# Two weights requested from another queue, turns into one bank, and new orders on every engine

## The chip, the cores and the metric

The kernel runs on all 8 cores of one Trainium2 chip. The batch has 32 items; each core computes 4 of them and shares nothing with the others. The metric is the device time of the slowest core in microseconds. Engines are named as in the profile: PE is TensorE (PEld its weight loads), DVE is VectorE, ACT is ScalarE, POOL is GpSimd, SP is SyncE.

## The reference

Each item is 256 tokens (nodes) of 256 features. A layer of masked attention with 8 heads of 32 features is followed by a layer that sums neighbours; both have a norm and a ReLU ahead and a residual.

```python
h = relu(layernorm(x))
q, k, v = (split_heads(h @ W.T + b) for W, b in ((Wq, bq), (Wk, bk), (Wv, bv)))
scores = where(adj == 0, -inf, q @ k.T / sqrt(32))
x = x + merge(softmax(scores) @ v) @ Wo.T + bo
h = relu(layernorm(x))
mi, mj = h @ Wi.T, h @ Wj.T
x = x + deg[:, None] * (mi + b) + adj @ mj
```

## The kernel before, in words

A core's four items run through the same steps, and the steps of different items are interleaved. There is no scheduler: the program of each engine is a list written by hand (or by a planner outside the file) at the end of its block, and semaphores hold the engines to each other. An engine works its list strictly in order, so a wait at one entry holds all that stand behind it. PE's list begins at line 942, ACT's at 394, DVE's at 667, POOL's at 291. In the lists `(n, u, ...)` is item and pair of heads, `(n, c)` item and half of the features, `(n, t)` item and tile of 128 tokens; items 0 (at the start) and 3 (in the second layer) are worked tile by tile.

The steps of item n:

- norm 1: `gather_1` and `moments_1` on DVE (statistics of X[n]), `scale_1` on POOL (variance plus epsilon, then the power -1/2), `norm_1` on DVE (items 0, 1) or POOL (2, 3).
- `turn_input` on PE: transposition into PSUM by `turn` (line 821), in halves of 64 rows. Each half writes its own bank, so one turn takes a pair of banks. `input_hi` (ReLU, rounded to fp32r, the high half) on ACT or DVE and `input_lo` (the rest, the low half, `relu_lo`, two instructions, one a bank) on DVE make HT. A product of two such numbers is three matmuls.
- `project_q`, `project_k`, `project_v` on PE. The weights are split likewise: `weight_hi` on ACT, `weight_lo` on DVE (k, q) or POOL (v, o, and the second layer's, called ji). `copy_q`, `copy_k`, `copy_v` add the bias on the way out of PSUM; for q and k DVE does it in two instructions, one a half.
- `scores(n, c)` on PE: four heads into four banks. `row_minima(n, h)` on DVE: mask, scale and row minimum of one head, in two instructions. `exps(n, h)` on ACT: exponentials and their sums, two instructions a head.
- `turn_probs(n, u)` on PE, turns in halves of 64 rows again, into a pair of banks; `copy_probs` on ACT or DVE moves them to PT. `reciprocals` (DVE), `spread_reciprocals` (POOL or DVE), `turn_denominators` (PE) and `copy_denominators` bring the sums to the same layout.
- `weigh(n, c)` on PE, `normalise` on DVE, `attended_hi` and `attended_lo`, `project_out` on PE, `add_input` on DVE (X1), the second norm (`gather_2`, `moments_2`, `scale_2`, `norm_2`), `turn_hidden`, `hidden_hi`, `hidden_lo`, `second_layer` (48 matmuls of 512 columns in all), `neighbours_hi`, `neighbours_lo`, `add_own`, `aggregate`, `add_aggregate`, `store`.

All eight banks of PSUM are handed round: the tuples in the lists are bank numbers, and `freed` names the readers that must be through before PE may write a bank again. `keep_busy` on PE multiplies zeros while nothing else is there to do at the start. SP requests every load, in the order of lines 194 to 207, and the stores.

The shape of a step on PE differs: projections, second layer and aggregation use the array whole (128 rows); turns use halves of 64 rows; scores use quarters of 32 rows; weighings quarters of 32 columns.

Of the kernel before, what the change touches and what calls it, by code (L numbers as in the profile page):

```python
# [24 lines left out]
def graph_layers(nc, x, weights, biases, bias_rows, adjacency, ident, out):  # L25
# [12 lines left out]
    with ExitStack() as ctx:  # L38
# [9 lines left out]
        def two(name, shape, dt=F32):  # L48
# [66 lines left out]
        scattered, den_ok, nb1_ok, nb2_ok, xn1_ok, hthi_ok, ht_ok, q_ok, k_ok, rdx_ok, r_mm, r_ok, othi_ok, ot_ok, xn2_ok, gthi_ok, gt_ok, mjhi_ok, mj_ok = (  # L115
            [sem(f"{n}_{i}") for i in range(B)]
            for n in ("scattered", "den_ok", "nb1_ok", "nb2_ok", "xn1_ok", "hthi_ok", "ht_ok", "q_ok", "k_ok", "rdx_ok", "r_mm", "r_ok", "othi_ok", "ot_ok", "xn2_ok",
# [35 lines left out]
        def turned(pair, t):  # L153

            blocks = FC * len(tiles(t))
            return banks[:, pair[0]:pair[1] + 1, :blocks * (P // 2)].rearrange("p g (k i) -> p g k i", k=blocks)

        def in_halves(a, t):
# [24 lines left out]
        def _(sp):  # L183
# [31 lines left out]
        def _(pool):  # L215
# [9 lines left out]
            def scale_1(n, t=None):  # L225
                pool.wait_ge(mv1_ok, entered(n, last(t)))
                inverse_deviation(rs1[n], ve1[n], mv1[n], t, ve1_ok, entered(n, last(t)), rs1_ok)

            def scale_2(n, t=None):
                pool.wait_ge(mv2_ok, left(n, last(t)))  # L230
                inverse_deviation(rs2[n], ve2[n], mv2[n], t, ve2_ok, left(n, last(t)), rs2_ok)
# [6 lines left out]

            def norm_1(n, t=None):
# [3 lines left out]
                normed(XN[n], X[n], mv1[n], rs1[n], t, xn1_ok[n])  # L243

# [46 lines left out]
            scale_1(0, 0)  # L291
            scale_1(0, 1)
            scale_1(1)
            weight_lo("v")
            degree_bias()
            add_out_bias(0)
            scale_1(2)
            norm_1(2)
            add_out_bias(1)
            scale_1(3)  # L300
            add_out_bias(2)
            norm_1(3)
            spread_reciprocals(0)
            second_layer_lo()
            weight_lo("o")
            add_out_bias(3)
# [3 lines left out]
            scale_2(0)  # L310
            norm_2(0)
            attended_lo(1)
            spread_reciprocals(2)
            add_deg_bias(1)
            scale_2(1)
            attended_lo(2)
            norm_2(1)
            add_deg_bias(2)
            scale_2(2)
            norm_2(2)  # L320
            add_deg_bias(3)
            scale_2(3, 0)
            scale_2(3, 1)

        @block.scalar
        def _(act):
            def weight_hi(w):
# [7 lines left out]
            def input_hi(n, t, pair):  # L335
# [5 lines left out]
                act.activation(in_halves(HT[n][:, HI], t), turned(pair, t), ACT.Relu).then_inc(hthi_ok[n], 1)  # L341
# [32 lines left out]
            def copy_denominators(n, pair):  # L374
                act.wait_ge(r_mm[n], 1)
                before(act, of_ok, n)
                act.activation(in_halves(RS[n], None), turned(pair, None), ACT.Copy).then_inc(r_ok[n], 1)
# [6 lines left out]
            def hidden_hi(n, t, pair):  # L384
                act.wait_ge(gt_mm, left(n, last(t)))
                before(act, ji_mm, n)
                act.activation(in_halves(GT[n][:, HI], t), turned(pair, t), ACT.Relu).then_inc(gthi_ok[n], 1)
# [5 lines left out]

            weight_hi("k")
            input_hi(0, 0, (0, 1))
            input_hi(0, 1, (2, 3))
            weight_hi("q")
            copy_k(0, 0, bank=4)
            copy_q(0, 0, bank=7)
            copy_q(0, 1, bank=6)  # L400
            weight_hi("v")
            copy_k(0, 1, bank=3)
            exps(0, 0)
            input_hi(1, None, (6, 7))
            exps(0, 1)
            exps(0, 2)
            exps(0, 3)
            second_layer_hi()
            copy_probs(0, 0, (6, 7))
            exps(0, 4)  # L410
            exps(0, 5)
            copy_probs(0, 1, (4, 5))
            input_hi(2, None, (6, 7))
            exps(0, 6)
            copy_probs(0, 2, (1, 2))
            exps(0, 7)
            copy_k(2, bank=7)
            exps(1, 0)
            exps(1, 1)
            copy_q(2, bank=5)  # L420
            copy_denominators(0, (3, 4))
            weight_hi("o")
            exps(1, 2)
            exps(1, 3)
            exps(1, 4)
            copy_probs(1, 0, (1, 2))
            attended_hi(0)
# [4 lines left out]
            copy_probs(1, 1, (5, 6))  # L432
            exps(2, 1)
            copy_probs(1, 3, (4, 5))
# [5 lines left out]
            attended_hi(1)  # L440
            exps(2, 7)
            copy_probs(2, 1, (4, 5))
            exps(3, 0)
            copy_probs(2, 2, (0, 1))
            exps(3, 1)
            exps(3, 2)
            hidden_hi(0, None, (0, 1))
            exps(3, 3)
            copy_probs(3, 0, (4, 5))
# [4 lines left out]
            copy_probs(3, 1, (0, 1))  # L454
            copy_probs(3, 2, (6, 7))
            copy_denominators(3, (6, 7))
            attended_hi(3, 0)
            attended_hi(3, 1)
            hidden_hi(1, None, (6, 7))
            hidden_hi(2, None, (4, 5))  # L460
            neighbours_hi(1, pair=(6, 7))
            hidden_hi(3, 0, (3, 4))
            hidden_hi(3, 1, (5, 6))
            neighbours_hi(3, 0, pair=(0, 0))
# [3 lines left out]
        def _(dve):  # L468
# [40 lines left out]

            def norm_1(n, t=None):  # L510
# [5 lines left out]
            def relu_hi(dst, pair, t, ok):  # L516
                dve.tensor_scalar(in_halves(dst[:, HI], t), turned(pair, t), 0.0, None, ALU.max).then_inc(ok, 1)

            def relu_lo(dst, pair, t, ok):

                for g in range(2):
                    done = dve.scalar_tensor_tensor(out=in_halves(dst[:, LO], t)[:, g], in0=turned(pair, t)[:, g], scalar=0.0,  # L522
                                                    in1=in_halves(dst[:, HI], t)[:, g].bitcast(F32), op0=ALU.max, op1=ALU.subtract)
                done.then_inc(ok, 1)

            def input_hi(n, t, pair):
                dve.wait_ge(ht_mm, entered(n, last(t)))
                if n >= 2:
                    dve.wait_ge(q_mm, entered(n - 2))
                    dve.wait_ge(k_mm, entered(n - 2))  # L530
                    dve.wait_ge(v_mm, n - 1)
                relu_hi(HT[n], pair, t, hthi_ok[n])
# [5 lines left out]
            def with_bias(n, c, bank, dst, bias, mm, ok):  # L538
# [48 lines left out]
            def spread_reciprocals(n, reused=True):  # L587
                dve.wait_ge(rd_ok, n + 1)
                if n >= 2 and reused:
                    dve.wait_ge(r_mm[n - 2], 1)  # L590
                dve.tensor_copy(RDX[n][:], RD[n][:].to_broadcast([P, TT, H, HD])).then_inc(rdx_ok[n], 1)

            def copy_denominators(n, pair):
                dve.wait_ge(r_mm[n], 1)
                before(dve, of_ok, n)
                dve.tensor_copy(in_halves(RS[n], None), turned(pair, None)).then_inc(r_ok[n], 1)
# [31 lines left out]
            def moments_2(n, t=None):  # L628
                dve.wait_ge(bn2_ok, left(n, last(t)))
                moments(mv2[n], bn2[n], t, mv2_ok)  # L630

# [37 lines left out]
            moments_1(0, 0)  # L669
            gather_1(0, 1)  # L670
            moments_1(0, 1)
            norm_1(0, 0)
            norm_1(0, 1)
            weight_lo("k")
            input_lo(0, 0, (0, 1))
            input_lo(0, 1, (2, 3))
# [6 lines left out]
            row_minima(0, 0, bank=5)  # L683
            row_minima(0, 1, bank=0)
            row_minima(0, 2, bank=1)
            row_minima(0, 3, bank=2)
            input_lo(1, None, (6, 7))
# [371 lines left out]
```

## Time and profile before

| | us |
|---|---|
| runs of the kernel before | 86.44 and 90.53, median 88.48 |
| the profiled execution | 85.97 |
| its span on the slowest core | 84.2 (8 cores: 83.3 to 84.2) |
| PE busy | 78.5 |
| DVE busy | 71.7 |
| ACT busy | 58.3 |
| POOL busy | 43.0 |

The span runs from the first to the last instruction on the slowest core. The granted clock of PE was at its full level on all cores (0.994 to 1.000). A duration of a record on PE is a latency; how often matmuls come is read from the start of one group to the start of the next, as in the chain that ended last.

### The profile page before, as it was taken

How to read it: one execution, taken by the hardware profiler on the slowest of the kernel's cores; microseconds unless marked ns; L12 is line 12 of the kernel's file. 1: busy time of each engine (PE TensorE's matmuls, PEld its weight loads, DVE VectorE, ACT ScalarE, POOL GpSimd, SP SyncE). 2: the span in 40 equal slices, each digit the busy share in tenths (PEclk: the TensorE clock that was granted, in tenths of full speed). 3: DMA queues.
4: the chain of work that ended last, by engine and by line, in shares of the span. 5: the costliest groups of instructions: out<-in, count | busy, mean ns of one | idle time of the engine just before them, and what ended most of it. 6: DMA issues, size and time to landing. Idle time of an engine off the chain costs nothing.

```text
span 84.2 us, 2549 instructions; the slowest of 8 cores (83.3 to 84.2 us)
## 1 busy us (share of the span) xinstructions
PE 78.5 (93%) x918; PEld 64.5 (77%) x918; DVE 71.7 (85%) x250; ACT 58.3 (69%) x171; POOL 43.0 (51%) x53
## 2 busy tenths in 40 slices
PE   5999797999999999999999999999999999999950
PEld 5997685899979765879965999579875798878840
DVE  0067679999979998999998999999999989889870
ACT  6006565999999999899999989989995440231200
POOL 1052048708989999261155962679868308400000
PEclk9999999999999999999999999999999999999997
DMA  0778999300000000000000000000000000300315
GB/s 17 230 136 259 281 287 376 135 6 0 0 12 0 0 0 8 0 0 0 0 8 4 0 0 8 0 0 12 0 0 0 0 12 0 125 4 0 123 47 204
DMA packets 2749, 4.82 MB, mean 57 GB/s; under 512 B 432, under 2 KB 816, under 8 KB 2736
## 3 DMA queue, kind: packets, MB, share of 16 engines
q1 hardware_dynamic: 2736, 4.66, 17.9%
q8 instruction: 7, 0.11, 0.5%
q14 instruction: 6, 0.05, 0.2%
HBM read 3.61 MB, written 1.05 MB: 55 GB/s over the span
## 4 chain that ended last, share of the span: by engine, by line
PE 79%; DMA 8%; DVE 4%; issue 2%; SPq 1%; ACT 1%; DVEq 0%
PE banks L817 15%; PE banks L809 13%; PE banks L925 13%; PE banks L881 11%; PE banks L867 10%; PE banks L893 9%; DMA raw_q<-in_weights 8%; PE banks L828 4%; PE banks L938 3%; SPq L185 1%; DVE X L665 1%; DVE PR L570 1%; DVE split_q L471 1%; ACT split_q L329 1%; DVE MJ L648 1%
## 5 line engine op out<-in xcount | busy, mean ns | idle before, releaser
L364 ACT ACTIVATE PR<-PR,MN 128x256 f32<-128x256 f32 x64 | 31.6, 500 | 0.0
L570 DVE CUSTOM_DVE_ANT_0 PR<-banks,mask 128x256 f32<-128x256 f32 x64 | 23.0, 419 | 0.8 <-PE banks L867 0.8
L236 POOL TENSOR_SCALAR XN<-X,mv,rs 128x256 f32<-128x256 f32 x10 | 12.2, 1229 | 0.7 <-POOL rs L223 0.7
L364 ACT ACTIVATION_READ_ACCUMULATOR PR<-PR,MN 128x1 f32 x64 | 12.4, 193 | 0.0
L372 ACT ACTIVATE PT<-banks 128x1024 f32<-128x1024 f32 x11 | 11.1, 1018 | 0.9 <-PE banks L881 0.8
L925 PE MATMUL banks<-split_ji,GT 128*128 128x512 f32 x48 | 11.7, 395 | 0.0
L881 PEld LDWEIGHTS banks<-idn,PR 64*128 64x128 f32 x256 | 8.9, 139 | 2.7 <-issue 2.0
L881 PE MATMUL banks<-idn,PR 64*128 64x64 f32 x256 | 10.3, 226 | 0.2
L925 PEld LDWEIGHTS banks<-split_ji,GT 128*128 128x128 f32 x48 | 8.8, 188 | 1.9
L867 PE MATMUL banks<-K,Q 32*128 32x256 f32 x128 | 9.2, 400 | 0.6 <-DVE MN L570 0.5
L221 POOL TENSOR_SCALAR ve<-mv 128x2 f32<-128x2 f32 (+1 forms) x10 | 2.3, 228 | 14.1 <-DVE mv L494 14.1
L289 POOL TENSOR_TENSOR X<-X,deg_bias 128x512 f32<-128x512 f32 x4 | 5.1, 1286 | 6.9 <-DVE X L622 6.9
L488 DVE BATCH_NORM_STATS2 bn<-X 128x6 f32<-128x256 f32 x16 | 6.1, 416 | 3.1 <-DMA X<-in_x 3.0
L893 PE MATMUL banks<-PT,V 128*32 128x256 f32 x128 | 8.4, 384 | 0.0
L803 PE MATMUL banks<-zeros 128*128 128x128 f32 x38 | 6.8, 348 | 1.0 <-DVE zeros L667 1.0
L809 PE MATMUL banks<-HT,split_k 128*128 128x256 f32 x48 | 7.0, 291 | 0.2 <-DVE HT L522 0.2
L223 POOL TENSOR_TENSOR rs<-ve,minus_half 128x2 f32<-128x2 f32 (+1 forms) x10 | 6.7, 673 | 0.8
L803 PEld LDWEIGHTS banks<-zeros 128*128 128x128 f32 x38 | 6.2, 256 | 1.2 <-DVE zeros L667 1.0
L867 PEld LDWEIGHTS banks<-K,Q 32*128 32x128 f32 x128 | 5.9, 184 | 1.6 <-issue 0.8
L809 PE MATMUL banks<-HT,split_q 128*128 128x256 f32 x48 | 6.7, 288 | 0.3 <-DVE split_q L471 0.3
L809 PEld LDWEIGHTS banks<-HT,split_k 128*128 128x128 f32 x48 | 6.0, 188 | 1.2 <-issue 0.7
L809 PEld LDWEIGHTS banks<-HT,split_q 128*128 128x128 f32 x48 | 6.0, 188 | 0.9 <-DVE split_q L471 0.5
(63 smaller groups left out, 133.9 us busy)
## 6 DMA issues: line engine op xcount, KB each, us to landing
X<-in_x SPq DMA_DIRECT2D x4, 256.0 KB, 7.3
out<-X SPq DMA_DIRECT2D x3, 256.0 KB, 2.1
raw_ji<-in_weights SPq DMA_DIRECT2D x1, 512.0 KB, 8.8
rows<-in_bias_rows SPq DMA_DIRECT2D x1, 384.0 KB, 8.6
raw_k<-in_weights SPq DMA_DIRECT2D x1, 256.0 KB, 4.6
raw_q<-in_weights SPq DMA_DIRECT2D x1, 256.0 KB, 6.5
adj_i<-in_adjacency SPq DMA_DIRECT2D x1, 256.0 KB, 7.2
raw_v<-in_weights SPq DMA_DIRECT2D x1, 256.0 KB, 8.1
```

Of the source, the lines that this page charges most:

```text
L223: pool.tensor_tensor(rs[:, span(t)], ve[:, span(t)], minus_half[:, span(t)], ALU.pow).then_inc(ok, 1)
L236: done = pool.tensor_scalar(dst[:, i], src[:, i], mv[:, i, 0:1], rs[:, i:i + 1], ALU.subtract, ALU.mult)
L364: done = act.activation(PR[n][:, h, t], PR[n][:, h, t], ACT.Exp, scale=-1.0, bias=MN[n][:, h, t:t + 1], accum_out=DEN[n][:, h, t:t + 1])
L372: act.activation(PT[n][:, u], banks[:, pair[0]:pair[1] + 1], ACT.Copy).then_inc(pt_ok[n][u], 1)
L570: done = dve.tensor_tensor_reduce(out=PR[n][:, h, t], in0=by_tile(bank, None)[:, t], in1=mask[:, t], scale=-SCALE, scalar=3e38, op0=ALU.ad ...
L803: pe.matmul(banks[:, bank, :P], zeros[:], zeros[:], start=True, stop=True)
L809: done = pe.matmul(dst[:, N * i:N * i + N], w[:, u, k, P * k_out:P * k_out + P], src[:, v, k], start=(m == 0), stop=(m == len(products) - 1))
L817: done = pe.matmul(by_tile(bank, t)[:, i], src[:, u, k, tokens(tile)], w[:, v, k], start=(m == 0), stop=(m == len(products) - 1))
L867: done = pe.matmul(by_tile(banks_of_heads[a], None)[:, t], Q[n][rows_a, c, tokens(t)], K[n][rows_a, c], start=True, stop=True)
L881: done = pe.transpose(banks[:, pair[g], at_col:at_col + P // 2], PR[n][rows_g, h, t, tokens(k)], idn[rows_g, rows_g])
L893: done = pe.matmul(in_chunks(bank, None)[HD * a:HD * a + HD, c].rearrange("p (t g i) -> p t g i", t=TT, g=2), V[n][:, k, HD * h:HD * h + H ...
L925: done = pe.matmul(banks[:, pair[tile]], GT[n][:, u, k, tokens(tile)], split_ji[:, v, k].rearrange("p w f -> p (w f)"), start=(m == 0), st ...
```

## The change

- Loads: the weights of k and q and the biases of both are requested by ACT, at the head of its list, and no longer by SP. The order of the rest on SP is as before.
- Whole turns: `turn` given one bank instead of a pair turns 128 rows at a time, in four instructions instead of eight, all into that bank; `turned`, `in_halves` and `relu_lo` follow (one instruction). It is used for the inputs of items 1 and 3, the denominators of item 0 and the hidden values of items 2 and 3; the other turns stay in halves.
- Bias: where DVE adds the bias of a whole item (q and k of items 1 and 3), it is one instruction over both halves, with the bias spread along the tokens.
- Variance: for item 0 in norm 1 and item 3 in norm 2 the sum with epsilon moves from POOL to DVE (`variance_1`, `variance_2`); POOL keeps the power (`scale_1_only`, `scale_2_only`).
- Orders: the lists of PE, ACT, DVE and POOL and all bank numbers are new. Some steps change engine: item 3's `input_hi` and item 2's `neighbours_hi` and `attended_hi` go from DVE to ACT, the `attended_hi` of items 0 and 1 from ACT to DVE, item 2's `norm_2` from POOL to DVE, item 3's `spread_reciprocals` from DVE to POOL.

```diff
 @block.sync
             load(X[0][:], x[0], x_loaded[0])
             load(idn[:], ident, ident_loaded)
-            load_weight("k", K_W)
-            load_weight("q", Q_W)
-            load(bias_cols[:], biases, bias_loaded)
             load(X[1][:], x[1], x_loaded[1])
...
 @block.scalar
+            load_weight("k", K_W)
+            load_weight("q", Q_W)
+            load(bias_cols[:], biases, bias_loaded)
             weight_hi("k")
...
             def turn(pair, src, t, mm):
                 stand_alone(pe, pe_passed)
+                if len(pair) == 1:
+                    for c in range(FC):
+                        for i, tile in enumerate(tiles(t)):
+                            done = pe.transpose(in_chunks(pair[0], t)[:, c, P * i:P * i + P], src[:, tile, P * c:P * c + P], idn[:])
+                    done.then_inc(mm, 1)
+                    return
...
             def relu_lo(dst, pair, t, ok):
-                for g in range(2):
+                for g in range(2) if len(pair) == 2 else (slice(None),):
...
             def with_bias(n, c, bank, dst, bias, mm, ok):
-                for i, k in enumerate(tiles(c)):
-                    done = dve.tensor_scalar(dst[:, k], banks[:, bank, N * i:N * i + N], bias[:, k:k + 1], None, ALU.add)
-                done.then_inc(ok, 1)
+                if c is None:
+                    dve.tensor_tensor(dst[:], in_chunks(bank, None), bias.rearrange("p (c a) -> p c a", a=1).to_broadcast([P, FC, N]),
+                                      ALU.add).then_inc(ok, 1)
+                else:
+                    dve.tensor_scalar(dst[:, c], banks[:, bank, :N], bias[:, c:c + 1], None, ALU.add).then_inc(ok, 1)
...
+            def scale_1_only(n, t):
+                pool.wait_ge(half_ve1_ok, t + 1)
+                pool.tensor_tensor(rs1[n][:, span(t)], ve1[n][:, span(t)], minus_half[:, span(t)], ALU.pow).then_inc(rs1_ok, 1)
...
+            def variance_1(n, t):
+                dve.wait_ge(mv1_ok, entered(n, t))
+                dve.tensor_scalar(ve1[n][:, span(t)], mv1[n][:, span(t), 1], LN_EPS, None, ALU.add).then_inc(half_ve1_ok, 1)
...
-            keep_busy(3, bank=4)
+            keep_busy(4, bank=7)
...
-            hidden_lo(0, None, (0, 1))
-            row_minima(3, 4, bank=6)
...
+            turned_adjacency()
+            hidden_lo(0, None, (4, 5))
+            normalise(2, bank=3)
+            row_minima(3, 4, bank=0)
```

Three places of the lists, before and after, as the instructions stand on their engines.

ACT, the head of its list; `raw_k` and `raw_q` are the weights as loaded, `split_k` and `split_q` their halves, `bias_cols` the biases, HT the turned input of item 0. Before:

```order
L329 ACT_TABLE_LOAD
L329 ACTIVATE split_k<-raw_k 128x512
L341 ACTIVATE HT<-banks 128x2x2x64 x2
L329 ACTIVATE split_q<-raw_q 128x512
L350 ACTIVATE K<-banks,bias_cols 128x256
L350 ACTIVATE Q<-banks,bias_cols 128x256 x2
```

And now:

```order
L339 DMA raw_k<-in_weights 128x512
L339 DMA raw_q<-in_weights 128x512
L339 DMA bias_cols<-in_biases 128x4
L346 ACT_TABLE_LOAD
L346 ACTIVATE split_k<-raw_k 128x512
L358 ACTIVATE HT<-banks 128x2x2x64 x2
L346 ACTIVATE split_q<-raw_q 128x512
L367 ACTIVATE K<-banks,bias_cols 128x256
```

The three requests stand ahead of the table load and all arithmetic of ACT.

ACT around the last exponentials; buffers ending in 1 are those of items 1 and 3 (here 3), in 0 of item 2 (GT_0: item 0). PR and DEN are exponentials and their sums, two rows a head, PT a copy of turned probabilities, GT the hidden values, RS the denominators, OT the attended values. Before:

```order
L364 ACTIVATE PR_1,DEN_1<-PR_1,MN_1 128x256 x2
L372 ACTIVATE PT_0<-banks 128x1024
L364 ACTIVATE PR_1,DEN_1<-PR_1,MN_1 128x256 x4
L387 ACTIVATE GT_0<-banks 128x2x4x64
L364 ACTIVATE PR_1,DEN_1<-PR_1,MN_1 128x256 x2
L372 ACTIVATE PT_1<-banks 128x1024
L364 ACTIVATE PR_1,DEN_1<-PR_1,MN_1 128x256 x8
L372 ACTIVATE PT_1<-banks 128x1024 x2
L377 ACTIVATE RS_1<-banks 128x2x4x64
```

And now:

```order
L381 ACTIVATE PR_1,DEN_1<-PR_1,MN_1 128x256 x4
L389 ACTIVATE PT_0<-banks 128x1024
L404 ACTIVATE GT_0<-banks 128x2x4x64
L394 ACTIVATE RS_0<-banks 128x2x4x64
L381 ACTIVATE PR_1,DEN_1<-PR_1,MN_1 128x256 x4
L399 ACTIVATE OT_0<-OF_0 128x512
L381 ACTIVATE PR_1,DEN_1<-PR_1,MN_1 128x256 x8
L389 ACTIVATE PT_1<-banks 128x1024 x3
L394 ACTIVATE RS_1<-banks 128x2x4x64
```

The copy of item 3's first pair that stood between heads 3 and 4 is behind head 7, as one of three; the high half of item 2's attended values and its denominators have come in.

PE from the second scores of item 1 on; XN is the normed input (of item 3 here), RDX the spread reciprocals and PR and PT the probabilities (of items 0 and 1), K and Q mark scores. Before:

```order
L867 MATMUL banks<-K,Q 128x256 x8
L809 MATMUL banks<-HT,split_q 128x256 x12
L881 MATMUL banks<-idn,PR 128x64 x16
L828 MATMUL banks<-idn,RDX 128x64 x8
L893 MATMUL banks<-PT,V 32x256 x8
L828 MATMUL banks<-idn,XN 128x64 x8
L867 MATMUL banks<-K,Q 128x256 x8
L893 MATMUL banks<-PT,V 32x256 x8
L881 MATMUL banks<-idn,PR 128x64 x16
```

And now:

```order
L891 MATMUL banks<-K,Q 128x256 x8
L826 MATMUL banks<-HT,split_q 128x256 x12
L845 MATMUL banks<-idn,XN 128x128 x4
L845 MATMUL banks<-idn,RDX 128x128 x4
L905 MATMUL banks<-idn,PR 128x64 x32
L917 MATMUL banks<-PT,V 32x256 x16
L891 MATMUL banks<-K,Q 128x256 x16
L826 MATMUL banks<-HT,split_q 128x256 x12
L826 MATMUL banks<-HT,split_k 128x256 x12
```

The two turns of 8 are whole turns of 4 next to the projection; the two weighings of item 0 stand together, and so do the two scores of item 2 and the projections of item 3.

## Rows read from the trace of the kernel before

**Rows 1.** The page, section 1: busy time, share and instructions.

```profile
PE 78.5 (93%) x918; PEld 64.5 (77%) x918; DVE 71.7 (85%) x250; ACT 58.3 (69%) x171; POOL 43.0 (51%) x53
```

**Rows 2.** Table by windows: us, then busy us of each engine, clock, DMA share, GB/s.

```profile
13.01:57.37 44.36, 43.51 (x634) 35.52 (x635) 42.48 (x168) 42.24 (x134) 29.91 (x30) 1.00 0.06 23
61.85:84.20 22.35, 19.25 (x178) 15.24 (x176) 18.00 (x45) 6.42 (x14) 6.35 (x9) 0.98 0.14 48
```

**Rows 3.** Timeline of the start: start us, us, engine, line, operation.

```profile
2.10 0.43 SPq L185 DMA_DIRECT2D raw_q<-in_weights  x1
...
5.89 0.22 POOL L221 TENSOR_SCALAR ve<-mv 128x1 f32<-128x1 f32 x1
...
7.75 0.88 DVE L522 SCALAR_TENSOR_TENSOR HT<-banks,HT 128x128 fp32r<-128x128 f32 x4
...
8.61 0.63 ACT L329 ACTIVATE split_q<-raw_q 128x512 fp32r<-128x512 f32 x1 [0.52 <-DMA raw_q<-in_weights]
...
9.27 0.69 DVE L471 TENSOR_TENSOR split_q<-raw_q,split_q 128x512 fp32r<-128x512 f32 x1 [0.65 <-ACT split_q L329]
...
10.02 1.70 PE L809 MATMUL banks<-HT,split_q 128*128 128x256 f32 x12 [0.29 <-DVE split_q L471]
```

**Rows 4.** Table by windows, columns as in rows 2: the first loads.

```profile
0.00:3.00 3.00, 1.96 (x9) 1.96 (x10) 0.17 (x1) 1.28 (x1) 0.29 (x5) 1.00 0.34 92
0.00:4.00 4.00, 2.96 (x14) 2.96 (x15) 0.17 (x1) 1.28 (x1) 0.29 (x5) 1.00 0.45 127
2.00:3.50 1.50, 1.50 (x9) 1.50 (x8) 0.00 (x0) 0.00 (x1) 0.00 (x0) 1.00 0.88 255
```

**Rows 5.** Timeline of VectorE, middle stage.

```profile
20.63 0.68 DVE L560 TENSOR_TENSOR V<-banks,rows 128x512 f32<-128x512 f32 x1
21.22 0.87 DVE L545 TENSOR_SCALAR Q<-banks,bias_cols 128x256 f32<-128x256 f32 x2
...
25.35 0.42 DVE L570 CUSTOM_DVE_ANT_0 PR<-banks,mask 128x256 f32<-128x256 f32 x1 [0.52 <-PE banks L867]
...
55.68 0.43 DVE L609 CAST OT<-OF 128x512 fp32r<-128x512 f32 x1
...
60.83 0.96 DVE L476 CAST adjT_r<-adjT_i 128x512 fp32r<-128x512 int32 x1
```

**Rows 6.** Timeline, the minima and exponentials of item 3.

```profile
56.99 1.03 ACT L372 ACTIVATE PT<-banks 128x1024 f32<-128x1024 f32 x1
...
57.37 0.42 DVE L570 CUSTOM_DVE_ANT_0 PR<-banks,mask 128x256 f32<-128x256 f32 x1
...
57.91 0.50 ACT L364 ACTIVATE PR<-PR,MN 128x256 f32<-128x256 f32 x1
```

**Rows 7.** Chain that ended last (start us, us, what), one piece a row.

```profile
15.76 1.62 PE banks L817 x12
...
21.59 1.41 PE banks L817 x12
...
29.47 0.64 PE banks L881 x16
...
42.46 1.00 PE banks L893 x16
...
52.97 1.86 PE banks L893 x32
...
62.09 1.14 PE banks L881 x32
```

**Rows 8.** Passes on zeros: timeline of weight loads, then their line's own view (ns min/median/max).

```profile
7.60 0.74 PEld L803 LDWEIGHTS banks<-zeros 128*128 128x128 f32 x6
...
L803 PE MATMUL banks<-zeros x38: 274/320/583, 1.0 to 8.3; 128*128 128x128 f32 x38
```

**Rows 9.** Timeline behind the last exponential.

```profile
61.85 1.95 ACT L372 ACTIVATE PT<-banks 128x1024 f32<-128x1024 f32 x2
...
64.61 1.07 PE L893 MATMUL banks<-PT,V 128*32 128x256 f32 x16
```

More of the change, by code:

```diff
@@ L340, in input_hi @@
                     act.wait_ge(v_mm, n - 1)
-                act.activation(in_halves(HT[n][:, HI], t), turned(pair, t), ACT.Relu).then_inc(hthi_ok[n], 1)
+                act.activation(in_halves(HT[n][:, HI], t, pair), turned(pair, t), ACT.Relu).then_inc(hthi_ok[n], 1)
             def with_bias(n, c, bank, dst, bias, mm, ok):
@@ L376, in copy_denominators @@
                 before(act, of_ok, n)
-                act.activation(in_halves(RS[n], None), turned(pair, None), ACT.Copy).then_inc(r_ok[n], 1)
+                act.activation(in_halves(RS[n], None, pair), turned(pair, None), ACT.Copy).then_inc(r_ok[n], 1)
             def attended_hi(n, t=None):
@@ L386, in hidden_hi @@
                 before(act, ji_mm, n)
-                act.activation(in_halves(GT[n][:, HI], t), turned(pair, t), ACT.Relu).then_inc(gthi_ok[n], 1)
+                act.activation(in_halves(GT[n][:, HI], t, pair), turned(pair, t), ACT.Relu).then_inc(gthi_ok[n], 1)
             def neighbours_hi(n, t=None, pair=(0, 1)):
@@ new lines, in _ @@
+            scores(0, 0, (3, 5, 6, 7))
+            project_k(0, 1, bank=0)
+            turn_input(1, None, (4,))
+            keep_busy(1, bank=2, freed=((k_ok[0], 2), (min_ok, 1),))
+            scores(0, 1, (2, 1, 3, 0))
+            project_v(0, bank=6, freed=((min_ok, 3),))
+            project_q(1, bank=5)
+            project_v(1, bank=4)
+            turn_probs(0, 0, (6, 7), freed=((v_ok, 1),))
+            turn_probs(0, 1, (1, 2), freed=((min_ok, 6),))
+            project_k(1, bank=3, freed=((min_ok, 7),))
@@ new lines, in _ @@
+            turn_probs(1, 0, (4, 5), freed=((min_ok, 15),))
+            weigh(0, 0, bank=2, freed=((min_ok, 16),))
+            weigh(0, 1, bank=2)
+            scores(2, 0, (0, 1, 6, 7), freed=((r_ok[0], 1),))
+            scores(2, 1, (3, 4, 5, 2), freed=((of_ok, 1), (pt_ok[1][0], 1),))
+            project_q(3, bank=0, freed=((min_ok, 17),))
+            project_k(3, bank=1, freed=((min_ok, 18),))
+            turn_probs(1, 1, (6, 7), freed=((min_ok, 20),))
+            project_out(0, bank=3, freed=((min_ok, 21),))
@@ new lines, in _ @@
+            turn_probs(1, 2, (4, 5), freed=((min_ok, 23),))
+            turn_probs(1, 3, (6, 7), freed=((pt_ok[1][1], 1),))
+            weigh(1, 0, bank=1)
+            turn_denominators(1, (3, 4), freed=((pt_ok[1][2], 1),))
+            weigh(1, 1, bank=1)
+            scores(3, 0, (0, 5, 6, 7))
+            turn_probs(2, 0, (3, 4), freed=((r_ok[1], 1),))
+            turn_probs(2, 1, (1, 2), freed=((of_ok, 2),))
+            project_v(2, bank=0, freed=((min_ok, 25),))
+            project_v(3, bank=5, freed=((min_ok, 26),))
@@ new lines, in _ @@
+            project_out(1, bank=6, freed=((min_ok, 27),))
+            turn_probs(2, 2, (2, 3), freed=((pt_ok[2][1], 1), (pt_ok[2][0], 1),))
+            turn_probs(2, 3, (0, 1))
+            turn_hidden(0, None, (4, 5), freed=((v_ok, 4),))
+            turn_denominators(2, (6, 7), freed=((x1_ok, 2),))
+            weigh(2, 0, bank=3, freed=((pt_ok[2][2], 1),))
+            weigh(2, 1, bank=3)
+            scores(3, 1, (0, 1, 6, 7), freed=((r_ok[2], 1),))
+            second_layer(0, pair=(4, 5))
@@ L1016, in _ @@
+            project_out(3, 0, bank=4)
+            project_out(3, 1, bank=5)
+            turn_hidden(2, None, (7,))
+            second_layer(1, pair=(2, 3))
+            turn_hidden(3, 0, (6,))
+            second_layer(2, pair=(0, 1))
+            turn_hidden(3, 1, (7,))
+            aggregate(1, bank=5)
+            second_layer(3, 0, pair=(4, 4))
             second_layer(3, 1, pair=(3, 3))
-            aggregate(2, bank=4)
-            aggregate(3, 0, bank=5)
-            aggregate(3, 1, bank=6)
+            aggregate(2, bank=6)
@@ L1022 @@
+            aggregate(3, 0, bank=2)
+            aggregate(3, 1, bank=5)
 def kernel(x, adj, L0_gnn_Wq, L0_gnn_bq, L0_gnn_Wk, L0_gnn_bk, L0_gnn_Wv, L0_gnn_bv, L0_gnn_Wo, L0_gnn_bo,
```

390 lines of the change are left out of this document (174 added, 216 removed).

## The prediction

> **What bounds the kernel now.** The page was read first. TensorE (PE) is busy 78.5 of 84.2 us [rows 1], but a share of the whole span mixes three stages, so the next view was the table by windows. From the first row minimum of item 0 (13.01) to the end of the minimum of item 3's fifth head (57.37) PE is busy 43.51 of 44.36 us, VectorE (DVE) 42.48 and ScalarE (ACT) 42.24: three engines are full at once, and DVE idles only 1.88 us [rows 2]. A gain on one of them shows only as far as the other two follow. From the last exponential (61.85) to the end, 22.35 us, ACT is busy 6.42 and PE 19.25 [rows 2]: there PE and the chain of the last item count. Before 13 us it is a chain of loads. So the sum is made along this path: the start, DVE up to the last heads' minima, ACT through the last exponentials, PE to the end. The profiled execution took 85.97 us, 1.77 more than its span. Of the two timed runs (86.44 and 90.53, median 88.48) it stands with the lower, so 85.97 is the base.
>
> **The start.** The first projection with Wq begins at 10.02 because q landed late: requested at 2.10, it was there when ACT began its high half at 8.61, DVE's low half ran 9.27 to 9.96, and PE followed 0.06 later. HT had been ready at 8.63 (7.75 + 0.88) [rows 3]. Moved to ACT's idle queue, k and q are requested some 0.9 us earlier: an issue on SP takes 0.43 us, and two loads stood ahead of them there.
>
> The variance sum moves from GpSimd (POOL) to DVE. On POOL the two of item 0 took 0.22 us each, the second (5.89) queued behind the first's power [rows 3]; a DVE addition on 128 elements I set at 0.1 us, so the second norm, and with it the end of HT, comes 0.35 us earlier: 8.28. Let d be what the first load, X[0], loses to k. Then PE starts the projection with k at 8.28 + d + 0.06, and its six matmuls (half of the 1.70 us for twelve) end at 9.19 + d; Wq's low half on DVE, 0.69 just behind HT, is done by then. So the q projection starts at 9.19 + d in place of 10.02. The fourth warming matmul fits ahead of HT.
>
> For d the DMA rows count. By 3.00 the engines had moved 3.00 x 92 = 276 KB, by 4.00 4.00 x 127 = 508 KB, and from 2.0 to 3.5 they were 88% busy [rows 4]. X[0] (256 KB) came first; shared evenly with k it is complete when 512 KB are moved, 1.05 us later: the upper end. The lower end is 0 (the second queue uses the free 12%, and the wait is latency); less than 0 is excluded, as traffic is added at that time and none taken away. I take 0.7, nearer the busy engines. So the start changes by 9.19 + 0.7 - 10.02 = -0.1 us, between -0.8 and +0.2. Later loads have the same bytes ahead of them as before.
>
> The Trainium skill (DMA: Bandwidth & Descriptors, "Rules for kernel authors") says that spreading requests over issuing engines saves only issue time, since they all run on the same 16 DMA engines and interleave. By that rule d is at its upper end and the start costs 0.2 us; the 88% row leans to it.
>
> **DVE in the middle.** Gone: the high half of item 3's input, a 512-wide read of PSUM, 0.68 like V's (20.63), now ACT's; of four biases one 512-wide instruction (0.68) stands for a pair of 0.87, 4 x 0.19 = 0.76 [rows 5]. Two low halves from one bank become one instruction for two, which I set at half that saving: 0.2 together. Added: two attended high halves for one that leaves, 0.43 net, and the cast of the turned adjacency, 0.96, which moves ahead of the last four minima [rows 5]. Net -0.25 us. Of the 1.88 us of idling I let 0.35 go, since a whole turn leaves one bank more for the scores that follow; most stays, because DVE still waits for PE at a new item (0.52 at 25.35). Together -0.6 us. Ends: -2.1 if all idling went, +0.3 if the new order adds a wait like that one. I take a value near the sum of work, as the idling is spread over places that the change keeps.
>
> **ACT through the last exponentials.** Before, a copy of probabilities (56.99) stood between item 3's heads 3 and 4; the minimum of head 4 was there when DVE went on at 57.37, the exponential began at 57.91 [rows 6]. That copy now stands behind the last exponential. So head 4 follows its minimum at once: -0.55 us, between -0.55 and 0 (if the attended high half of item 2, now just ahead of head 4, is late itself: it waits for a normalisation that DVE makes behind the cast and one low half). Up to there ACT has a copy and an attended half less and one input half more, so it is no later than DVE.
>
> **PE: whole turns and fewer changes of shape.** Turns of 64 rows cost 0.64 for 16 and 1.14 for 32: 0.031 each and 0.14 for coming from another shape; the weighings 1.00 for 16 and 1.86 for 32: again 0.14; a projection 1.62 behind scores but 1.41 behind a projection: 0.21 [rows 7]. Along PE's list the shape changes 49 times before and 39 times after (six entries into turns, two into weighings, one each into scores and projections fewer): 9 x 0.14 + 0.21 = 1.47 us less. Forty half turns at 0.031 (1.25 us) become twenty whole ones, a shape with no row. From below: a whole turn moves the columns of two half ones, 0.06, and I exclude less for that reason; from above, six 128x128 passes on zeros loaded in 0.74 us, the last taking 0.19 of it, so 0.11 apart [rows 8]. Twenty cost 1.2 to 2.2; I take 0.085, the middle, 1.7. So PE gets 1.0 us lighter (0.5 to 1.5), but while DVE and ACT set the pace that buys only idling.
>
> **Last exponential to the end.** Now three copies follow on ACT where two did (1.95 for two), and the last weighing waits for the third: 61.85 + 2.9 + 0.05 = 64.8 against 64.61 before [rows 9]. With its partner just ahead it then takes 0.86 for 1.00 [rows 7]: nothing gained or lost. Behind it the turns of items 2 and 3, whole now, save one entry and return (0.35) and cost 0.2 more. I take -0.1, between -0.4 and +0.6 (the last norm's power now waits behind an addition on POOL, hidden by item 2's second layer).
>
> **Sum.** -0.1 - 0.6 - 0.55 - 0.1 = -1.35: 85.97 - 1.35 = 84.6 us. (2% of 85.97 is 1.72 us, about what a measurement of this kernel can tell from no change.)
>
> **Rivals.** *X[0] is not held up* (d = 0): the start gives 0.7 more and the rest follows: 83.9. For it, 12% of the DMA engines' time was free and the transfer itself is short (256 KB at 255 GB/s [rows 4], 1.0 us); against it, the 88%.
>
> *The order hides nothing*: DVE keeps its idling and waits more, ACT waits for the attended half, so both middle terms vanish: 85.97 - 0.2 = 85.8. For it, the cast stands ahead of that half on a full engine; against it, ACT has less to do by then.
>
> *Whole turns do not overlap*, each finishing before the next loads. Then one costs a whole record, 0.27 us by the shortest on zeros [rows 8]: 20 x 0.27 - 1.25 - 1.47 = +2.7 us on a PE without room, 88.7. It makes the kernel slower by over 2% from 0.22 a turn on: (1.72 + 1.25 + 1.47) / 20. For it, no row shows the shape; against it, the half turns, whose records overlap to 0.031 apart.
>
> The Trainium skill (TensorE: Matmul & The Clock Gate, "Part 4: PE-mode transpose") gives about 275 ns for a full transpose inside a kernel; read as a rate that is this rival's time, read as a latency it leaves the forecast as it is. No run here shows it yet.
>
> **Chances.** Forecast 0.47, X[0] free 0.28, nothing hidden 0.18, turns in series 0.07. Faster by over 2% (below 84.25): three tenths of the forecast (0.14) and three quarters of the first rival (0.21), 0.35. Slower by over 2% (above 87.7): 0.08, nearly all of the last. Within: 0.57. The range reaches past the first rival, with some idling gone too, to 83.3, and past the second, with some waits added, to 86.6.
>
> **What would show it.** Right: X[0] first read at 4.5 to 5.0, the q projection starting near 9.9 without a wait for its weights, head 4's exponential directly behind its minimum, whole turns 0.06 to 0.11 apart, the last exponential ending near 60.6. Wrong: X[0] read at 4.0 (a start better by 0.7), whole turns over 0.2 apart, ACT idle ahead of item 2's attended half by more than 1 us, or PE waiting over 2 us in the middle for banks.

## The result and the profile after

The changed kernel took 86.90 us (median of 22 runs, 86.33 to 89.86) beside 86.48 us for the kernel before (21 runs, 86.07 to 90.88): a ratio of 1.0053 with a 95% interval of 1.003 to 1.0077, so 0.5% slower, where 84.6 us had been predicted. (In some executions of either kernel one or more cores fall behind the others, mostly at a lower granted clock; ratios here compare the other executions alone, medians and ranges take all, and of the profiled execution after, where cores 5 and 6 show it, the rows below are those of core 0 unless another is named.)

Span and mean granted clock of each core, after:

```profile
core 0: 83.8 us, clock 1.000
core 1: 84.3 us, clock 1.000
core 2: 85.1 us, clock 1.000
core 3: 84.5 us, clock 1.000
core 4: 83.8 us, clock 1.000
core 5: 86.5 us, clock 0.980
core 6: 86.7 us, clock 0.980
core 7: 83.8 us, clock 0.995
```

Before, the eight spans lay between 83.3 and 84.2. Now three cores lie 0.4 us under the slowest of those and five lie above it; the slowest core is the time.

The start on core 0, timeline as in [rows 3]:

```profile
0.72 0.40 ACTq L339 DMA_DIRECT2D raw_k<-in_weights  x1
0.73 0.38 SPq L191 DMA_DIRECT2D X<-in_x  x1
...
1.15 0.46 ACTq L339 DMA_DIRECT2D raw_q<-in_weights  x1
...
4.64 0.43 DVE L509 BATCH_NORM_STATS2 bn<-X 128x6 f32<-128x256 f32 x1 [3.65 <-DMA X<-in_x]
...
8.37 0.62 ACT L346 ACTIVATE split_q<-raw_q 128x512 fp32r<-128x512 f32 x1
...
9.94 1.60 PE L826 MATMUL banks<-HT,split_q 128*128 128x256 f32 x12
```

ACT splits q without a wait, and the q projection starts at 9.94: 10.02 before. X[0] is first read at 4.64. But core 0 is one of the lucky three. The first read of X[0], cores 0 to 7, from the timelines of VectorE (us):

| | 0 | 1 | 2 | 3 | 4 | 5 | 6 | 7 |
|---|---|---|---|---|---|---|---|---|
| before | 3.90 | 3.61 | 3.48 | 4.03 | 3.39 | 3.84 | 3.38 | 4.02 |
| after | 4.64 | 5.15 | 6.02 | 5.33 | 4.73 | 6.08 | 6.53 | 4.62 |

X[0] loses 0.6 to 3.2 us. Which core loses how much changes from execution to execution: in the profiled executions of three runs below with the same requests (a3_no_warm, a4_more_dve, b3_cast_on_pool) the eight cores read at 4.24 to 6.09, and core 0 at 4.46, 5.28 and 5.65. On cores 5 and 6 there is a second price. Core 5, timeline of PE, then the table by windows:

```profile
5.68 1.39 PE L820 MATMUL banks<-zeros 128*128 128x128 f32 x9
8.29 0.34 PE L852 MATMUL banks<-idn,XN 64*128 64x64 f32 x4 [1.22 <-issue]
...
9.42 1.98 PE L820 MATMUL banks<-zeros 128*128 128x128 f32 x8
```

```profile
9.00:13.00 4.00, 3.90 (x22) 3.82 (x22) 3.84 (x13) 1.17 (x4) 0.49 (x2) 0.57 0.90 241
```

The zeros that fill the start end at 7.07, PE has nothing for 1.22 us, and from 9 to 13 us the granted clock averages 0.57, near the lower of the two levels (1.2 and 2.4 GHz): eight passes on zeros take 1.98 us there, 1.16 on core 0. A late X[0] and an idle PE do not always bring this. Core 2 idled 0.92 us and kept its clock, and so did core 1 in the run a2_before_act below, after a longer pause (timeline of PE; the clock from 8 to 12 us is 1.00):

```profile
7.82 0.34 PE L834 MATMUL banks<-idn,XN 64*128 64x64 f32 x4 [1.77 <-DVE XN L505]
```

The ratio above does not contain this second price.

The end of the attention, after: VectorE and ScalarE, timeline. The two minima of item 3's head 4 start at 56.32 and 56.67, its exponentials at 57.13:

```profile
56.67 0.42 DVE L586 CUSTOM_DVE_ANT_0 PR<-banks,mask 128x256 f32<-128x256 f32 x1
...
57.13 0.51 ACT L381 ACTIVATE PR<-PR,MN 128x256 f32<-128x256 f32 x1 [0.22 <-DVE MN L586]
...
60.60 0.49 ACT L381 ACTIVATE PR<-PR,MN 128x256 f32<-128x256 f32 x1
...
61.09 2.94 ACT L389 ACTIVATE PT<-banks 128x1024 f32<-128x1024 f32 x3
```

The exponential now begins 0.04 us behind its minimum (56.67 + 0.42), and the last one ends at 61.09, 48.26 us behind the first minimum (12.83); before it was 48.85 (from 13.01 to 61.85). Up to here 0.59 us is gained. Behind it, that is given back: the second layer's last product ends 17.50 us later (78.59), before 17.12 (78.97).

Why, the windows show once they are cut by PE's own steps: from the first minimum to item 3's last scores, and from there to the last second-layer product. The kernel before (core 7), then after (core 0), columns as in [rows 2]:

```profile
13.01:55.15 42.14, 41.33 (x590) 33.80 (x589) 40.30 (x162) 40.28 (x128) 27.77 (x27) 1.00 0.07 24
55.15:78.97 23.82, 23.78 (x238) 18.98 (x235) 22.22 (x64) 12.48 (x33) 12.29 (x15) 1.00 0.04 13
```

```profile
12.83:54.93 42.10, 41.79 (x581) 34.66 (x580) 40.14 (x158) 40.23 (x129) 27.82 (x28) 1.00 0.06 21
54.93:78.59 23.66, 23.66 (x230) 19.16 (x227) 20.97 (x62) 13.01 (x34) 9.82 (x12) 1.00 0.07 24
```

In the second stretch PE is busy 23.78 of 23.82 us before and 23.66 of 23.66 after: it waits for nobody. Nor does it in the first, past the second scores. The chain of the kernel before, of which [rows 7] took durations, says it directly, for from 14.62 to 78.98 it is PE alone but for four gaps:

```profile
11.71 1.12 PE banks L867 x16
...
14.62 1.15 PE banks L867 x16
...
23.89 0.10 issue
...
33.83 0.13 issue
...
46.18 0.06 issue
...
56.95 0.04 issue
...
76.15 2.83 PE banks L925 x12
```

So PE idled 0.33 us in 64.36 (0.12 in the chain after, from 14.64 to 78.60), and what counts is PE's own list. The chain after, on core 0, to hold against [rows 7]:

```profile
11.54 1.07 PE banks L891 x16
...
13.63 0.48 ACT K L367
...
14.15 0.49 PE banks L820 x2
14.64 1.08 PE banks L891 x16
...
29.27 0.87 PE banks L845 x8
...
31.28 1.94 PE banks L917 x32
...
75.79 2.81 PE banks L949 x12
```

Eight whole turns (L845) took 0.87 us, 0.109 each, where sixteen half ones had taken 0.64 with their change of shape. Thirty-two weighings (L917) took 1.94 where [rows 7] have 1.86. Ahead of the second scores (14.64) stands a product of zeros (L820) that the change put there, and it waits for K from ACT: from the first scores to the second 3.10 us, before 14.62 - 11.71 = 2.91.

From the first minimum to the last second-layer product each kernel has a length of its own, nearly the same on every core: 65.91 to 65.98 us before, 65.70 to 65.75 after. The change made it 0.22 shorter, and the start of the cores that come last longer by more. The experiments use that length, since it leaves the start out.

### The profile page after: what moved, and what is told of

Same layout as the page of the kernel before. It is cut to its first block, busy times and chain, and to the rows that moved or that the text cites. A ratio compares the mean times of both kernels' runs of the same rounds, so it can differ in the third digit from the quotient of the medians.

```text
span 86.7 us, 2505 instructions; the slowest of 8 cores (83.8 to 86.7 us)
## 1 busy us (share of the span) xinstructions
PE 80.3 (93%) x902; PEld 67.3 (78%) x902; DVE 70.7 (82%) x245; ACT 58.8 (68%) x172; POOL 40.2 (46%) x48
## 3 DMA queue, kind: packets, MB, share of 16 engines
HBM read 3.61 MB, written 1.05 MB: 54 GB/s over the span
## 4 chain that ended last, share of the span: by engine, by line
PE 83%; DMA 7%; DVE 4%; issue 2%; ACT 1%; DVEq 0%; ACTq 0%
PE banks L826 15%; PE banks L834 14%; PE banks L949 13%; PE banks L905 11%; PE banks L891 10%; PE banks L917 9%; DMA X<-in_x 7%; PE banks L820 4%; PE banks L852 3%; PE banks L962 2%; PE banks L845 2%; DVE X L679 1%; DVE bn L509 1%; ACT K L367 1%; DVE MJ L662 1%
## 5 line engine op out<-in xcount | busy, mean ns | idle before, releaser
L820 PE MATMUL banks<-zeros 128*128 128x128 f32 x42 | 9.1, 394 | 1.2 <-DVE zeros L681 1.0
L239 POOL TENSOR_SCALAR XN<-X,mv,rs 128x256 f32<-128x256 f32 x8 | 9.8, 1232 | 0.7 <-POOL rs L226 0.7
L820 PEld LDWEIGHTS banks<-zeros 128*128 128x128 f32 x42 | 8.1, 294 | 1.7 <-DVE zeros L681 1.0
L917 PE MATMUL banks<-PT,V 128*32 128x256 f32 x128 | 8.1, 384 | 0.1
L834 PE MATMUL banks<-split_o,OT 128*128 128x256 f32 x48 | 6.6, 286 | 0.0
L834 PE MATMUL banks<-split_v,HT 128*128 128x256 f32 x48 | 6.4, 284 | 0.0
```

The source lines that it names most:

```text
L239: done = pool.tensor_scalar(dst[:, i], src[:, i], mv[:, i, 0:1], rs[:, i:i + 1], ALU.subtract, ALU.mult)
L820: pe.matmul(banks[:, bank, :P], zeros[:], zeros[:], start=True, stop=True)
L834: done = pe.matmul(by_tile(bank, t)[:, i], src[:, u, k, tokens(tile)], w[:, v, k], start=(m == 0), stop=(m == len(products) - 1))
L917: done = pe.matmul(in_chunks(bank, None)[HD * a:HD * a + HD, c].rearrange("p (t g i) -> p t g i", t=TT, g=2), V[n][:, k, HD * h:HD * h + H ...
```

## Experiments

**Where does the start lose?** Theory: k and q, requested at the same time as X[0] on another queue, hold X[0] up. Rival: the order in the middle, or the start's other edits. Two kernels: the changed one with the requests back on SP, and the one before with the requests on ScalarE and nothing else.

```diff
 SP, behind load(idn)
+load_weight("k", K_W); load_weight("q", Q_W); load(bias_cols, ...)
 ScalarE, first entries
-load_weight("k", K_W); load_weight("q", Q_W); load(bias_cols, ...)
```

> The changed kernel with the weights of k and q and the biases requested from SP again, in the old place; all else as changed. Theory (X[0] is held up by k and q on the second queue, on all cores and unequally): X[0] is first read at 3.4 to 4.0 us on every core as in the kernel before (4.6 to 6.1 in the changed one), the first row minimum of the slowest core comes at 13.0 or earlier, and the time is about 86.0, some 0.9 under the changed kernel and 0.4 under the kernel before. Rival (the slow part is the new order in the middle): X[0] comes early, but the time stays at 86.9.

Ratio to before 0.9977 (0.994 to 1.0013): 0.0076, or 0.66 us, under that of the changed kernel (the median of all eleven executions is 86.65 us). X[0] is read at 3.23 to 4.15 again. The theory holds in sign and misses part of the 0.9. Timeline of core 1:

```profile
1.04 6.19 PE L820 MATMUL banks<-zeros 128*128 128x128 f32 x30 [1.04 <-DVE zeros L681]
...
5.10 0.40 DVE L520 TENSOR_SCALAR XN<-X,mv,rs 128x256 f32<-128x256 f32 x1
...
7.16 0.34 PE L852 MATMUL banks<-idn,XN 64*128 64x64 f32 x4
```

The norm is done at 5.50, and the turn waits until 7.16 for the thirty passes on zeros: X[0] back in time and the variance's move find PE occupied by its own filling.

```diff
 the kernel before: ScalarE, first entries
+load_weight("k", K_W); load_weight("q", Q_W); load(bias_cols, ...)
 SP, behind load(idn)
-load_weight("k", K_W); load_weight("q", Q_W); load(bias_cols, ...)
```

> The kernel before with only one part of the change: the weights of k and q and the biases requested from ACT. Theory (the second queue holds X[0] up): X[0] first read at 4.6 to 6.1 us, the first row minimum 0.3 to 1.2 us later than before on the various cores, the time 87.2 to 87.5 against 86.4. Rival (the requests alone are harmless, and X[0] is late for another reason): first minimum at 12 to 13 us and 86.4.

1.0122 (1.0047 to 1.0196), from two of four executions (87.28 and 87.50 us; the median of all four is 88.1); X[0] is read at 4.24 to 5.66 on the eight cores, and the first minimum comes at 12.67 to 14.10 (before 12.01 to 13.02). The requests alone make the kernel slower; nothing of the new order is in this run. Not all of it lies in the start: the length is 65.98 and 66.01 on two cores, but 66.18 to 66.24 on the other six, where the turns of probabilities behind the last scores take 1.63 us for 1.40 (from their start to the next step's, core 2). Why was not looked for, so that differences of length of some 0.2 us can have other causes than the lists.

**Which engine sets the pace in the middle?** First the zeros ahead of the second scores:

```diff
-keep_busy(1, bank=2, freed=((k_ok[0], 2), (min_ok, 1),))
-scores(0, 1, (2, 1, 3, 0))
+scores(0, 1, (2, 1, 3, 0), freed=((min_ok, 1),))
```

> The changed kernel without the one product of zeros ahead of the second scores of item 0, which waits for K; the scores take over its wait for the first minimum. Theory (PE sets the pace from there to the end): the second scores start some 0.4 us earlier behind K's copy, and everything behind them too, 86.5 against 86.9. Rival (DVE and ACT set the pace): the second scores come earlier, the last minimum and the end do not, 86.9.

1.0031 (1.0005 to 1.0057), 86.73 us, too near the 1.0053 for the ratio to tell them apart. The second scores start 0.37 us earlier behind the first, and the length goes to 65.54 to 65.61, 0.18 less: half of the 0.37 is left at its end, where the theory had all of it.

Then work added on VectorE (a cast of the adjacency whose result nobody needs yet), and work taken from it (the kernel's own cast moved to POOL). The texts on record price both at 0.9 us, but only the added cast took that much (0.85 to 0.87); the kernel's own, in its new place, took 0.39 on every core (timeline of VectorE, core 0, after):

```profile
54.59 0.39 DVE L497 CAST adjT_r<-adjT_i 128x512 fp32r<-128x512 int32 x1
```

```diff
 VectorE, ahead of moments_1(3)
+dve.wait_ge(adjT_loaded, N_DMA)
+dve.tensor_copy(adjT_r[:], adjT_i[:])
```

> The changed kernel with one more cast of the turned adjacency (0.9 us of DVE) ahead of item 0's end, before moments_1 of item 3; its result is overwritten by the same cast later. Theory (PE sets the pace): DVE's waits for PE just behind (0.18 and 0.37 us) take up most of it, the end moves by 0.4 us or less, at most 87.3. Rival (DVE's work sets the pace in the middle, as the prediction had it): the last minimum and the end move by 0.9, to 87.8.

1.0117 (1.0006 to 1.0228), from two of four executions (87.15 and 87.55 us; the median of all four is 88.16); the length is 66.13 to 66.19, 0.43 more. Half of the addition arrives, and the chain of core 1 names it, so that VectorE is close behind PE at this place:

```profile
24.06 0.85 DVE adjT_r L716
```

```diff
 VectorE
-turned_adjacency()
 POOL, ahead of second_layer_lo()
+pool.wait_ge(adjT_loaded, N_DMA)
+pool.tensor_copy(adjT_r[:], adjT_i[:]).then_inc(adj_turned, 1)
```

> The changed kernel with the cast of the turned adjacency made by POOL in its wait for the second layer's weights, so that DVE has 0.9 us less to do ahead of the last four minima. Theory (PE sets the pace): from the first minimum to the last product of the second layer 65.75 us as in the changed kernel, within 0.1. Rival (the prediction's: DVE's work sets the pace of the middle): 64.9 to 65.2.

Executed once, at 86.61 us; the length is 65.71 to 65.77, as in the changed kernel. The 0.39 us taken from VectorE buys nothing: up to the end of the minima of item 3's head 4, 44.2 us behind the first minimum in both, VectorE idles 2.36 us instead of 2.04 (core 0). So far a gain there is hidden behind something else.

Last, 0.9 us of work added on PE, where ScalarE and VectorE have plenty to do:

```diff
 TensorE
+keep_busy(4, bank=0, freed=((ht_ok[2], 1),))
 project_k(2, bank=0)
```

> The changed kernel with four products of the zeros (eight passes) added on TensorE ahead of the projection of k for item 2, beside other work on every other engine; the output is unchanged. By the theory that TensorE sets the pace in the middle (its waits there add to 0.1 to 0.3 us in 40 us, and taking 0.9 us of VectorE's work away moved nothing), all of the added work arrives: at 0.11 us a pass 0.9 us, so from the first minimum to the end of the last second-layer product about 66.6 us on every core (65.73 to 65.76 in the changed kernel), and a median of about 87.8 us. By the rival of the prediction (VectorE and ScalarE set the pace, and TensorE has about 1 us of idling), it is absorbed: 65.7 to 65.9 us, and a median of about 86.9 us. Between them, near 66.2, the three engines share the bound, as 0.9 us more on VectorE gave 0.42.

1.0133 (1.0053 to 1.0214), 88.03 us; the length is 66.57 to 66.60 on the cores at the full clock: 0.86 more. The chain of core 0:

```profile
25.75 1.09 PE banks L820 x8
26.84 1.44 PE banks L826 x12
```

1.09 came in, and the projection behind it, which no longer follows scores, took 1.44 for 1.63: 0.90 net, and 0.86 of it arrives at the end. By the rival 0 to 0.15 should have. PE sets the pace.

**Can both faults be mended?** The changed kernel with the requests on SP and without the zeros ahead of the second scores (the first and third edits together; the 66.65 in the text on record stands for the 86.65 above):

> The changed kernel with the three requests back on SP and without the one product of zeros ahead of the second scores. Theory (the two losses are apart and add up): 0.2 under the same kernel with that product (66.65 median there, ratio 0.998 to before), so a ratio to before of about 0.995, 86.1; from the first minimum to the last product with the second layer's weights 65.55 us as in the run without that product. Rival (the product costs nothing once X[0] is early): 0.998.

0.9953 (0.9921 to 0.9985), from three of seven executions (85.74, 85.86 and 86.27 us; the median of all seven is 87.23): half a per cent under the kernel before and one per cent under the changed one. The length is 65.49 to 65.61, so 0.4 under the kernel before. The first turn still comes at 6.0 to 7.5, behind the zeros. So fewer zeros:

```diff
-keep_busy(15, bank=2)
+keep_busy(10, bank=2)
```

> The run before with ten products of zeros at the start instead of fifteen. Theory (with X[0] early the first turn waits for the zeros: norm done at 4.94 to 5.86 plus 0.41, turn at 6.05 to 7.54): the zeros end by 5.6, the first turn follows the norm by 0.1 us on all cores, the q projection of the slowest core then waits for q's landing and starts near 9.9 instead of 10.4, and the time falls by 0.3 to 0.5, ratio 0.990 to 0.992. Rival (without the zeros PE's clock falls to its lower level and the projections take longer): the q projection takes over 1.8 us or starts no earlier, ratio 0.995 or more.

0.9997 (0.9969 to 1.0025): the gain is lost. On core 1 the turn now follows the norm at once, and the first minimum comes at 11.70, where the kernel before had 12.01 at the earliest; but cores 6 and 0 go otherwise. Timeline of core 1, then PE's of core 6 and its table by windows:

```profile
5.00 0.40 DVE L520 TENSOR_SCALAR XN<-X,mv,rs 128x256 f32<-128x256 f32 x1
5.55 0.34 PE L852 MATMUL banks<-idn,XN 64*128 64x64 f32 x4
```

```profile
6.33 0.34 PE L852 MATMUL banks<-idn,XN 64*128 64x64 f32 x4 [1.17 <-issue]
...
10.24 2.06 PE L826 MATMUL banks<-HT,split_q 128*128 128x256 f32 x12
```

```profile
4.00:8.00 4.00, 2.73 (x22) 2.27 (x22) 3.09 (x12) 1.46 (x4) 1.19 (x2) 0.99 0.94 195
8.00:12.00 4.00, 4.00 (x23) 4.00 (x23) 3.44 (x12) 1.27 (x3) 0.95 (x2) 0.59 0.77 159
```

X[0] is later there (4.11) than on core 1 (3.29), PE idles 1.17 us, then the clock averages 0.59 and the projection takes 2.06 for 1.60. Core 0 loses as much at the full clock, and elsewhere. VectorE, timeline of core 0, the norm of item 1:

```profile
11.82 1.70 DVE L520 TENSOR_SCALAR XN<-X,mv,rs 128x256 f32<-128x256 f32 x2 [0.37 <-POOL rs L229]
```

On core 1 these two instructions take 0.73 us together, on core 0 the second alone takes 1.37, and the first minimum stands behind it: 13.44, though the q projection had started at 9.12. POOL's low half of v (L266) runs there from 11.99 to 13.37. One instruction of this norm took 1.35 to 1.50 us in the same way on core 5 here, on core 3 in the run before this one (its slowest core, 85.4 us at the full clock) and on cores 3 and 7 in a1_sp_weights, each time while POOL worked on v's low half or the addition behind it, and on no core of the other profiled executions. That POOL is the cause was not tried. Spans run from 82.5 to 84.6 (core 6; core 0 84.3), and the longest counts.

Last, q and the biases on ScalarE again, but held until VectorE has set the zeros, which puts q's request at 1.02, behind X[0]'s at 0.73, and k third on SP (1.63):

```diff
 ScalarE, first entries
-load_weight("k", K_W)
+act.wait_ge(zeros_set, 1)
 load_weight("q", Q_W); load(bias_cols, ...)
 SP, behind load(idn)
+load_weight("k", K_W)
```

> As the run with ten zeros, but q and the biases requested from ACT, held until DVE has set the zeros (about 1.0 us), k third on SP as before. Theory (the engines of the DMA are shared, q early means X[0] late): X[0] first read at 3.8 to 5.0, between the kernel before and the changed one, q no longer last, no net gain over the run with ten zeros, ratio 0.990 to 1.000. Rival (a second queue brings q early for nothing if k stays behind X[0]): X[0] at 3.3 to 4.1, the q projection at 9.3 or earlier on all cores, ratio 0.985.

1.0141 (1.01 to 1.0182), 88.03 us (ten zeros and no zeros ahead of the second scores, as in the run above). X[0] came early, at 3.33 to 3.75: q on the second queue, 0.29 us behind it, does not hold it up. But the cost moved to k. Timeline of ScalarE on core 1:

```profile
6.52 0.63 ACT L347 ACTIVATE split_k<-raw_k 128x512 fp32r<-128x512 f32 x1 [3.29 <-DMA raw_k<-in_weights]
```

k, now requested behind q, is split as late as 8.15 on other cores (4.64 to 6.53 before), and PE idles ahead of its projections; four cores show 0.96 to 0.98 of the clock. Neither expectation had this.

## Why the prediction was wrong

Of the 2.3 us between 84.6 and 86.90, 0.5 is the base: 85.97, one profiled execution, lies below all 21 timed runs of the kernel before (86.07 to 90.88, median 86.48). The rest is the change, forecast at -1.35 and measured at +0.46 (0.0053 of 86.48).

The terms, on core 0 after against core 7 before (us; the measured ones add to the difference of the two spans, 83.8 - 84.2):

| term | predicted | measured |
|---|---|---|
| start, to the first minimum | -0.1 | -0.17 here; other cores below |
| VectorE, to head 4's minimum | -0.6 | -0.19 (43.49 for 43.68) |
| ScalarE, through the last exponentials | -0.55 | -0.40 |
| last exponential to the end | -0.1 | +0.37 |

**The path was the wrong one; this is the step that failed first.** The prediction made its sum "along this path": VectorE, then ScalarE, then PE, and said of PE's savings that "while DVE and ACT set the pace that buys only idling". It is the other way round. Three engines were full, but one of them, PE, waited for nobody after the second scores (0.33 us of 64.36). Two mechanisms were seen rightly (head 4's exponential behind its minimum, less work on VectorE), and they gave 0.59 us up to the last exponential; that was not on the path, since PE had the second layer to do meanwhile, and its list was over only 0.22 earlier. The VectorE term shows the same: from the first minimum to the end of those of item 3's head 4 its work fell by 0.33 us (42.15 for 42.48), more than the 0.25 in the sum, but its idling, of which 0.35 was to go, grew from 1.88 to 2.04. (The cast priced at 0.96 took 0.39; which entries took more than their price was not followed.) The three runs on load agree: 0.9 us more on PE arrives as 0.86, 0.9 us more on VectorE as 0.43, 0.39 us less on VectorE as nothing. ScalarE was neither loaded nor relieved by itself; that it is off the path rests on PE's gapless chain and on the run with more work on PE.

**The PE term, worth everything by that path, was mis-sized.** "1.0 us lighter (0.5 to 1.5)" measured 0.40 past the second scores: 14.62 to 78.98 before, 14.64 to 78.60 after. The whole turn costs 0.109, the upper bound, not the middle 0.085: twenty times 0.024 is 0.48. The merged weighings took 1.94, 1.93 and 1.99 rather than 1.86: 0.28. These two would leave 0.24 of the 1.0; the other 0.16 was not followed. And ahead of that stretch the zeros waiting for K added 0.19, which the prediction did not price at all. So 0.21 is left of the length on these two cores. Why a weighing of 32 is longer than before was not tried.

The Trainium skill (TensorE: Matmul & The Clock Gate, "Part 4: PE-mode transpose") gives about 275 ns for a transpose (its measurement names bf16, this case has fp32): as a latency the trace agrees (272 ns, mean of one record below), as a rate it is two and a half times too long, and the rival that read it so is out (0.87 for eight). View by lines, core 0 after:

```profile
L845 PE MATMUL banks<-idn,XN 128*128 128x128 f32 x16 | 2.6, 272 | 0.0
```

**The start was right on one core and wrong for the chip.** With d = 0.7 the q projection was to start at 9.9; on core 0 d was about 0.7 and it started at 9.94. But d was worked out as one number from one core's trace, with 0 to 1.05 as its bounds; the eight cores measured 0.6 to 3.2, and the slowest one is the time: first minima run from 12.82 to 14.21 on the cores at the full clock (12.01 to 13.02 before). The time's +0.46 us plus the 0.22 gained behind the first minimum make 0.68 lost at the start, about what putting the requests back returned (0.66). The even sharing with k alone, from which the upper bound came, left out q, which was requested 0.43 us behind k, and the seven other cores that load at the same time. The last run speaks against q: requested on the second queue 0.29 us behind X[0], with k not there, it left X[0] at 3.33 to 3.75 (3.38 to 4.03 before), whereas here k's request (0.72) stands beside X[0]'s (0.73). What makes d so unequal over the cores stays open. Of the 1.8 us by which the change was off, some 0.8 lies here (-0.1 forecast, 0.68 lost) and 1.0 behind the first minimum (-1.25 forecast, -0.22 measured).

The Trainium skill (DMA: Bandwidth & Descriptors, "Rules for kernel authors") has the rule that issuing engines share the same 16 DMA engines; the prediction cited it and took a d below it. The first two runs agree with the rule: the requests alone delayed X[0] by 0.5 to 1.9 us on every core, and with the requests back on SP it came at 3.23 to 4.15 again.

**Of the rivals**, an X[0] not held up is refuted by the table of reads, whole turns in series by 0.109. "The order hides nothing" (85.8) was nearest in time, but for another reason than it gave: VectorE and ScalarE did get through 0.59 earlier, and they were not on the path.

## What to carry to other kernels

When several engines are full at once, ask of each how long it waits, not how busy it is: follow the chain, and if one engine's pieces stand there without gaps, price the change in that engine's list first and everything else only where it makes that engine wait. A load moved ahead on a second queue is paid by the load that is needed first; on eight cores take the latest core, not the one on the page. Zeros that fill a start cost time if the data come early (the turn stands behind them); with fewer of them PE can stand idle on a core whose data come late. And an earlier start can bring together work that had been apart, as VectorE's norm and POOL's low half of v.

## What the runs showed of the hardware

- Equal programs on eight cores get their first load at very different times once k and q are requested beside it on a second queue: 4.62 to 6.53 us, against 3.38 to 4.03 with one queue.
- On three cores where PE idled 1.17 to 1.95 us at the start (cores 5 and 6 after, core 6 with ten zeros), its granted clock then averaged 0.57 to 0.59 over a stretch of 4 us, and its passes took up to 1.7 times as long (1.98 for 1.16). On three others PE idled 1.68 to 1.77 us at the same place and the clock stayed at 1.00 (core 1 of a2_before_act, core 4 of a4_more_dve, core 5 of b2_more_pe). What decides between the two, no run here shows.
- A whole turn of 128 rows (0.109 us) costs over three times a half one (0.031), though it moves twice as much: what it saves is only the changes of shape.
- One VectorE instruction can take over twice as long in one place as in another. The cast of the adjacency took 0.95 to 0.96 us on all eight cores before, beside an addition on POOL (L289, 1.29), and 0.39 to 0.40 on all eight after, beside an instruction of 0.23 there; the norm of item 1 took 0.41 a tile, and 1.35 to 1.50 on the five cores named above. That POOL's work is the reason fits both, but no run moved it alone.
